# Splitting the first gate/up product and reordering the last tiles of a fused adaLN block

**Trace summary.** One profiled execution on the slowest core, in us unless ns is written; L12 is line 12 of the kernel. 1 busy time (PEld: TensorE's weight loads), 2 busy tenths in 40 slices (PEclk: granted clock), 3 DMA queues, 4 the chain that ended last, 5 costly groups with the idle time before them and its releaser, 6 DMA issues. The chain is left out here.

```text
span 936.0 us, 18400 instructions
## 1 busy us (share of the span) xinstructions
PE 789.8 (84%) x4020; PEld 348.7 (37%) x4020; DVE 818.7 (87%) x2146; ACT 659.2 (70%) x1283; POOL 667.9 (71%) x689
## 2 busy tenths in 40 slices
PE   3545888889988988988988988987679999999996
PEld 1222222323323332332322323321245565556664
DVE  2799899989988988988988988998589999999983
ACT  3341699989998998998998898985544454444441
POOL 2357687988987987987987987682366666666662
PEclk9876899999999999999999999997999999999999
DMA  8886212122122132122122112120022212211210
GB/s 298 273 273 188 64 35 80 59 85 74 53 93 71 36 101 77 42 97 70 55 97 68 57 62 71 55 85 13 6 74 60 61 49 84 70 60 37 90 40 23
DMA packets 58235, 76.90 MB, mean 82 GB/s; under 512 B 8168, under 2 KB 48752, under 8 KB 58176
## 3 DMA queue, kind: packets, MB, share of 16 engines
q1 hardware_dynamic: 53120, 63.74, 22.3%
q10 hardware_dynamic: 5056, 12.59, 3.8%
HBM read 58.08 MB, written 17.97 MB: 81 GB/s over the span
## 5 line engine op out<-in xcount | busy, mean ns | idle before, releaser
L1354 DVE CUSTOM_DVE_ANT_0 PS<-PS,arena 128x512 f32<-128x512 f32 x512 | 342.7, 708 | 2.9 <-PE PS L1728 2.5
L1728 PE MATMUL PS<-KS,QS 112*128 112x512 f16 x512 | 198.0, 394 | 49.3 <-DMA KS<-qk_d 25.5
L1047 ACT ACTIVATE PT<-PT 128x512 f32<-128x512 f32 (+1 forms) x288 | 206.4, 719 | 11.0 <-DVE PT L1380 9.8
L1380 DVE TENSOR_TENSOR PT<-PS,arena 128x512 f32<-128x512 f32 x224 | 153.5, 687 | 45.4 <-PE PS L1765 32.7
L1765 PE MATMUL PS<-QS,KS 114*128 114x512 f16 x512 | 165.5, 386 | 22.4 <-ACT PM L1055 10.8
L697 POOL TENSOR_TENSOR PT<-PT,arena 128x512 f32<-128x512 f32 x120 | 151.8, 1273 | 23.6 <-ACT PT L1055 23.4
L1782 PE MATMUL PS<-PT,Vc 128*32 128x512 f32 x768 | 139.1, 615 | 23.7 <-ACT OT L1044 13.6
L697 POOL TENSOR_TENSOR PM<-PM,arena 128x512 f32<-128x512 f32 x120 | 150.5, 1271 | 9.1 <-ACT PM L1055 9.1
L1860 PE MATMUL PS<-WGU,Vn 128*128 128x512 f16 (+1 forms) x576 | 126.0, 365 | 5.2 <-DVE arena L1564 2.9
L1728 PEld LDWEIGHTS PS<-KS,QS 112*128 112x128 f16 x512 | 49.6, 97 | 204.1 <-DVE mx L1354 92.2
L1901 PE MATMUL PS<-WDN,arena 128*128 128x256 f32 (+1 forms) x384 | 100.7, 392 | 1.9 <-ACT arena L1157 1.9
(11 more groups left out here) (174 smaller groups left out, 1357.7 us busy)
## 6 DMA issues: line engine op xcount, KB each, us to landing
qk_d<-QHL SPq DMA_DIRECT2D x32, 256.0 KB, 2.1
QS<-qk_d SPq DMA_DIRECT2D x64, 128.0 KB, 2.7
KS<-qk_d SPq DMA_DIRECT2D x64, 128.0 KB, 2.7
arena<-rows_h ACTq DMA_DIRECT2D x4, 1792.0 KB, 11.6
X<-x SPq DMA_DIRECT2D x8, 512.0 KB, 3.6
MODL<-mod_d SPq DMA_DIRECT2D x16, 256.0 KB, 3.6
wraw<-x SPq DMA_DIRECT2D x8, 512.0 KB, 3.6
x_d<-wraw SPq DMA_DIRECT2D x8, 512.0 KB, 2.9
```

Of the source, the lines that this page charges most:

```text
L1047: nc.scalar.activation(p, p, ACT.Exp).then_inc(done, 1)
L1354: nc.vector.tensor_tensor_reduce(out=score_bank(N_S * g + t), in0=score_bank(N_S * g + t), in1=G[:, HG * g + t // QT, x0:x0 + S][:, ::-1], ...
L1380: nc.vector.tensor_tensor(PT[:, u % 2, o, :], psT[:, o, :], H32[:, HG * g + OUTER[o], y0:y0 + S][:, ::-1], ALU.add)\
L1728: nc.tensor.matmul(score_bank(N_S * g + t), QS[0:ROWS_S, h, P * qt:P * (qt + 1)], KS[0:ROWS_S, h, :], start=True, stop=True).then_inc(s_re ...
```

**Old kernel.**

| what | us |
|---|---|
| time, median of 3 runs (lowest to highest) | 943.49 (941.97 to 943.94) |
| profiled execution: its time / the profile's span | 938.07 / 936.0 |
| busy TensorE / VectorE / ScalarE / GpSimd over the span | 789.8 / 818.7 / 659.2 / 667.9 |
| first gate/up product of tile 0 starts | 669.85 |
| TensorE busy in the 200 us from 700 to 900 | 197.88 |
| VectorE busy in the same 200 us | 190.75 |
| last down product starts / last residual add ends | 929.72 / 933.74 |

**Reference program.**

```python
# x: (8, 512, 256); 16 heads of 16; inner width 704; softmax attention, then the FFN
h = layernorm(x) * (1 + ca) + sa
x = x + ga * attention(h)                  # per batch: 16 heads, 512 x 512 scores, values, normalise
h = layernorm(x) * (1 + cb) + sb
def fp4_linear(x, w):                      # both sides quantised in blocks of 16 along k
    return einsum('bsk,nk->bsn', fp4(x), fp4(w))
gate, up = fp4_linear(h, w_gate), fp4_linear(h, w_up)        # 256 -> 704 each
y = fp4_linear(silu(gate) * up, w_down)                      # 704 -> 256, input quantised again
out = x + gb * y
```

**Modification.** Tile 0's gate/up product is issued in three parts, one for each PSUM bank: the first behind unit 14 of the last batch, the second ahead of the last weighing, the third behind it. ScalarE runs a Silu on a one-column dummy ahead of its copy of the last attention outputs. In the last two steps and behind them, VectorE's residuals move behind the quantising operations of the h tiles. The transposes of tiles 30 and 31 are made whole, six chunks into banks 1 and 2, and only behind the steps; both come ahead of the two last down products, and the last down product writes bank 0 in place of bank 5.

```diff
@@ ScalarE
                 if u in F_XT:
                     f_evac_xT(F_XT[u], F_XT[u] % 2)
+            act.wait_ge(svec_made, 4)
+            nc.scalar.activation(warm[:, :], svec[:, :], ACT.Silu).then_inc(silu_warm, 1)
             evac_out(B - 1, NG - 1)
...
-                if inside(-1):
+                if inside(-1) and inside(1):
                     f_evac_hT(t - 1, (j - 1) % 2, 0)
...
+            def f_evac_last(t, s):
+                act.wait_ge(f["hT"], 2 * t + 2)
+                act.wait_ge(f["dn"], t - 1)
+                nc.scalar.activation(f_hT[:, s, 0:3, :], whole[:, 0:3, :], ACT.Copy).then_inc(f["hTe"], 1)
+                nc.scalar.activation(f_hT[:, s, 3:5, :], whole[:, 3:5, :], ACT.Copy)
+                nc.scalar.activation(f_hT[0:64, s, 5, :], whole[0:64, 5, :], ACT.Copy).then_inc(f["hTe"], 1)
 
             f_silu(0)
             steps(act, act_step)
-            f_evac_hT(TILES - 2, (TILES - 2) % 2, 1)
-            f_evac_hT(TILES - 1, (TILES - 1) % 2, 0)
-            f_evac_hT(TILES - 1, (TILES - 1) % 2, 1)
+            f_evac_last(TILES - 2, (TILES - 2) % 2)
+            f_evac_last(TILES - 1, (TILES - 1) % 2)
@@ VectorE
-            def f_residual(i, j, t, shifted=TILES):
+            def f_residual(i, j, t, shifted=TILES, bank=5):
...
-                nc.vector.tensor_tensor(own_x, PS[:, 5, 0:D], f_gb, ALU.mult).then_inc(f["yg"], 1)
+                nc.vector.tensor_tensor(own_x, PS[:, bank, 0:D], f_gb, ALU.mult).then_inc(f["yg"], 1)
...
-                if inside(-3):
+                if inside(-3) and two:
                     f_residual(*tile_at(i, j, -3), t - 3, t + 3 if three else TILES)
                 hq.largest(t, f_hb[:, j % 2])
...
+                if not two:
+                    hq.inverse(t)
                 if before:
                     hq.add(t - 1)
-                hq.inverse(t)
+                if two:
+                    hq.inverse(t)
+                else:
+                    f_residual(*tile_at(i, j, -3), t - 3)
...
             steps(dve, dve_step)
+            hq.add(TILES - 1)
+            hq.take(TILES - 1)
             f_residual(B - 1, 1, TILES - 3)
-            for op in (hq.add, hq.take):
-                op(TILES - 1)
-            for t in (TILES - 2, TILES - 1):
-                f_residual(B - 1, t % QT, t)
+            f_residual(B - 1, 2, TILES - 2)
+            f_residual(B - 1, 3, TILES - 1, bank=0)
@@ TensorE
                     f_transpose_x(F_XT[u])
+                if u == UNITS - 2:
+                    f_gate_up(0, 0, (0,))
+
+
+            pe.wait_ge(biased_late, 2 * LEAD)
+            f_gate_up(0, 0, (S,))
             weigh(B - 1, UNITS - 1)
-
-
             for o in range(2):
                 pe.wait_ge(biased_outer[o], biases_on_dve(B - 1, UNITS - 1, o))
-            pe.wait_ge(biased_late, 2 * LEAD)
-            f_gate_up(0, 0)
+            f_gate_up(0, 0, (2 * S,))
             outputs_T(B - 1, NG - 1, misc(B - 1, "o3", True))
...
+            whole = PS[:, 1:3, :].rearrange("p b n -> p (b n)")[:, 0:KD * P].rearrange("p (c n) -> p c n", n=P)
+
+            def f_transpose_last(t, evacuated):
+                pe.wait_ge(f["hq"], t + 1)
+                pe.wait_ge(f["hb"], TILES)
+                pe.wait_ge(f["hTe"], evacuated)
+                for kc in range(KD):
+                    rows = min(P, INNER - P * kc)
+                    last = nc.tensor.transpose(whole[0:rows, kc, :], f_hq[:, P * kc:P * kc + rows], ident[:, :])
+                last.then_inc(f["hT"], 2)
...
-                if inside(-1):
+                if inside(-1) and inside(1):
                     f_transpose_h(t - 1, 0)
 
             steps(pe, pe_step)
-            f_transpose_h(TILES - 2, 1)
+            f_transpose_last(TILES - 2, 2 * (TILES - 2))
+            f_transpose_last(TILES - 1, 2 * (TILES - 1))
             f_down(TILES - 2, (TILES - 2) % 2)
-            f_transpose_h(TILES - 1, 0)
-            f_transpose_h(TILES - 1, 1)
-            f_down(TILES - 1, (TILES - 1) % 2)
+            f_down(TILES - 1, (TILES - 1) % 2, bank=0)
```

More of the change, by code:

```diff
@@ L132, in adaln_block @@
         svec = sb("svec", [P, 1])
+        warm = sb("warm", [P, 1])
         svec_down = sb("svec_down", [P, 1])
@@ L278, in adaln_block @@
             "st_middle", "st_copied", "biased_pool", "biased_late"))
-        exp_pool = sem("exp_pool")
+        exp_pool, silu_warm = sem("exp_pool"), sem("silu_warm")
         pv_done, ot_done = sem("pv_done"), sem("ot_done")
@@ L1893, in f_transpose_h, with f_down @@
                 last.then_inc(f["hT"], 1)
-            def f_down(t, s, chunks=range(KD)):
+            whole = PS[:, 1:3, :].rearrange("p b n -> p (b n)")[:, 0:KD * P].rearrange("p (c n) -> p c n", n=P)
+            def f_transpose_last(t, evacuated):
[6 more added lines that the diff above has]
+                last.then_inc(f["hT"], 2)
+            def f_down(t, s, chunks=range(KD), bank=5):
                 if 0 in chunks:
                     pe.wait_ge(f["hTe"], 2 * t + 2)
-                    wait(pe, f["yg"], t)
+                    if bank == 5:
+                        wait(pe, f["yg"], t)
                 for kc in chunks:
                     rows = min(P, INNER - P * kc)
-                    last = nc.tensor.matmul(PS[:, 5, 0:D], f_hT[0:rows, s, kc, :], WDN[0:rows, kc, :], start=(kc == 0),
+                    last = nc.tensor.matmul(PS[:, bank, 0:D], f_hT[0:rows, s, kc, :], WDN[0:rows, kc, :], start=(kc == 0),
                                             stop=(kc == KD - 1))
```

**Predicted.** TensorE was taken to bind from 690 us to the end without gaps, so only the FFN's two ends matter. Front 3.3 us plus end 2.1 us made 5.4 us, giving 938.1 us, range 935.9 to 940.6.

**Outcome.** The edit saved 0.64% of the run time.

The kernel after took 936.99 us in the median (932.8 to 940.89 in ten executions) against 942.73 us before (938.86 to 950.79). The ratio is 0.9936 with a 95% interval of 0.9909 to 0.9963, so it is faster by 6.0 us (3.5 to 8.6). One execution of either kernel spreads over 8 us and more; the two profiled ones, with spans of 936.0 and 935.7 us, show almost no difference as wholes and have to be compared stretch by stretch.

What follows compares the result with a forecast made beforehand.

Steps and rivals of the forecast that it cites:

- What the first tile gains is kept: FFN loop from 690 us to the end: tiles follow on TensorE without a gap, so the first tile's gain lasts.
- The front, 3.3 us: Start of the FFN: tile 0's gate/up product ends about 3.6 us earlier with Silu's table loaded; 3.3 us taken as gain.
- The last third of the product: Tile 0's gate/up product: only some 1.3 us stays behind the last weighing, which itself comes about half a microsecond later.
- with the gap filled I expect no fall of the clock: Front, TensorE: filling nearly two idle microseconds ahead of the last weighing was to keep the clock from falling.
- tile 2's rounding on VectorE would wait for work behind the last outputs' division: Front: tile 2's rounding waits for GpSimd, so VectorE can't use all of Silu's gain of near 5 us.
- The end, 2.1 us: End of the FFN: the last down product starts at 927.6 in place of 929.72 us, giving 2.1 us.
- the rounding of tile 31 on GpSimd start 0.4 us earlier: End: rounding of tile 31 gains only some 0.4 us, because ScalarE's step for that tile is a long chain.
- the down product of tile 30 leaving the place between the transposes: End, TensorE: it starts about where it did, at 923.2 us, and the last down product follows at once for 3.05 us.
- one slow down product: End: tile 30's down product takes 4.44 us at the fallen clock, as before.
- The strongest way to the other side: Both last down products at half rate (about 6.1 us each), front under 1 us: 945.2 us; chance of slower 0.04.

**Why the prediction was right.**

The prediction gave 938.1 us, from a front of 3.3 us and an end of 2.1 us; the measured 936.99 us lies in its range of 935.9 to 940.6. Both terms were about right, but two steps under them were not: the fall of the clock at the front did not go away, and the end's gain came by another road.

**The main cause.** The kernel is 6.0 us faster (3.5 to 8.6) because serial work was taken out of two joints whose time TensorE's gapless loop hands on to the end. At the front, two thirds of tile 0's gate/up product and Silu's table load no longer stand behind the last weighing: with that part of the change alone the second part of tile 31's gate/up product came 3.23 us earlier, counted from an exponential of ScalarE that starts ahead of everything the change moves (242.46 us against 245.69). At the end, with that part alone, the way from that point to the last residual took 21.42 us against 23.49, 2.07 us less with one slow stretch of clock in each, and 2.35 us less where neither met one (19.75 with TensorE kept busy, 22.10 in the old order). Timed alone, the two parts brought 2.5 us (0.7 to 4.3) and 2.4 us (0.3 to 4.4).

**What the first tile gains is kept.** Right. The front's gain was there at tile 31, some 220 us later, to a few hundredths in three kernels that have the whole front (242.49, 242.46 and 242.46 us against 245.69); two kernels with the old front took 245.72 and 245.70.

**The front, 3.3 us.** Right in size, 3.20 to 3.23 us. The last third of the product took 1.15 us where 1.3 was forecast, and the change put the weighing some 0.2 us later where half a microsecond was. Counted from the weighing itself, the gain looks like 3.43 to 3.45 us, since that leaves those 0.2 us out. One step under it missed: "with the gap filled I expect no fall of the clock". The fall did not go away, it moved. Tile 0's product no longer ran at half clock, but tile 2's did, at 5.43 us in place of 3.74, behind four microseconds in which TensorE was busy for 0.8 us; with the product split and the table left where it was, it was tile 1's, at 5.41 us. Counted from the weighing, the gain is 5.06 us at the multiply by up and 4.25 us at GpSimd's multiply of tile 1, and loses 0.8 us to that product by the last tile. That tile 2's rounding on VectorE would wait for work behind the last outputs' division came as said: it stood 0.96 us for ScalarE. But the table was not hidden by it: with the split in place, taking the load out of the way gave another 0.86 us at the last tile, in traces whose half-clock product lay at different tiles. With the product left in one piece, the early load gave nothing there (240.57 us against 240.47), in a trace whose clock had fallen before the weighing began; its worth at equal clock is not known.

**The end, 2.1 us.** Right at equal clock, by another road than forecast. The prediction let the rounding of tile 31 on GpSimd start 0.4 us earlier and put the gain on the down product of tile 30 leaving the place between the transposes. With the end's part alone, rounding started 1.65 us earlier (11.62 us into the stretch, 13.27 before). The chain from GpSimd's scaling of tile 31 to its rounding, with ScalarE's step in it, took 4.63 us in both; it was the scaling that came 1.65 us earlier, as VectorE no longer does a residual ahead of it. And tile 30's down product started 0.57 us later than before, not at the same time. With TensorE's and ScalarE's new order but VectorE's old one, tile 31's rounding started at 13.24 us and the stretch took 23.95 us, 21.3 us with its slow part taken off: 0.8 us of the 2.35. By these traces the rest needs VectorE to quantise ahead of the residuals; the times don't show it, since that kernel was timed 2.4 us faster (0.3 us slower to 5.0 us faster), as the whole end was.

**The clock at the end.** The forecast charged one slow down product, 4.44 us as in the trace of before. What came was a draw: the old end met no fall, one, one and three in four traces and took 22.10, 23.49, 23.78 and 26.16 us. In the trace of the whole change two falls ate most of the gain, 22.92 us against 23.49. The strongest way to the other side, both last down products at half rate, was too dark: their pair took 6.93 to 7.90 us in the three traces with a fall and 5.93 at full clock. The forecast 2.1 us is met where each order draws one fall; the whole change's own trace alone, with 0.57 us, would have spoken against it.

The Trainium skill, "TensorE: Matmul & The Clock Gate", Part 1, says that the clock gate passes pulses by how busy the array has lately been, that it knows two rates and that the chip's look at activity runs free of the kernel, so that the transition point varies from run to run. The traces agree: four executions with the same instructions at the end lost up to 4.1 us to it (26.16 less 22.10), and 1.7 us of added products between the last transposes came with a clock of 1.00 to the last product. The Trainium skill, "ScalarE: Activation LUTs", What ACT_TABLE_LOAD costs, gives 1283 ns for a table load and about 1380 ns for a drain beside it. The load took 1.28 us in every trace here, as stated, but no such drain shows: with the split alone Silu began 1.40 us after the product's end, load included, and in the whole change the load began 0.01 us behind ScalarE's operation before it and the dummy Silu 0.02 us behind the load, so that here its 1.28 us is the whole price.

**What stays open.** The timed 6.0 us and the 5.6 us of the stretches (3.2 at the front, with one half-clock product on either side, and 2.35 at the end, with none) agree within the interval, but how often each order of work draws a fall was seen in eight traces only: all three with TensorE's new order and nothing added showed one, and three of four with the old order. What the change costs or spares in the mean through the clock isn't known.

**What to carry to other kernels.**

Where a loop runs without gaps on one engine, look at the joints: an operation that needs several banks can be issued bank by bank as each comes free, and a first activation on a dummy column moves a table load beside other work. At the end, put the chain that the last tile needs ahead of what only has to be finished, on every engine of that chain: half of the reordering gave a third of its worth in the one trace there is. Short stretches of a trace, counted from an event ahead of everything the change moves (the last weighing was not one: the change put it 0.2 us later), settle differences of 1 us that whole-kernel times spread over 8 us cannot.

**What the hardware showed that I had not expected.**

- Filling a gap moved the half-clock stretch to a later thin place, one or two tiles on, and did not save it: one gate/up product of 5.4 us in place of 3.7 was left in each kernel with the split.
- With the product in one piece and an early table load, the clock had fallen before the last weighing began (the granted clock was 0.50 from its start); in the three other traces with the product in one piece it was 1.00 through the weighing and fell in the product.
- The same instructions, with the same gaps, met a fall of the clock in one execution and not in another: the down product of tile 29 took 3.05 us before and 4.74 us after, behind an equal sequence of TensorE's work.
- Seven unused products (1.68 us) in the gap between the last transposes, and two in each of two short gaps ahead, went with a clock at full to the end; the whole kernel was timed at 933.6 us, the lowest median of all.
